# A four-element transformer kernel: the order of VectorE's work between two layers at the end of each attention

### What is the reference?

```python
x = L0_attn_x                                              # (4, 512, 128)
x = _layernorm(x + _L0_attn_ref(x, ...), axis=-1)          # x1
x = _layernorm(x + _L0_ffn_ref(x, gate_w, w1, w2, w3), axis=-1)   # x2
x = _layernorm(x + _L1_attn_ref(x, Wq, Wk, Wv), axis=-1)   # x3
x = _layernorm(x + _L1_ffn_ref(x, W1, b1, ...), axis=-1)   # y
# _L0_ffn_ref
logits = xf @ gate_w.T
...
h = silu(einsum('td,edh->teh', xf, w1)) * einsum('td,edh->teh', xf, w3)
out = einsum('te,ted->td', cw, einsum('teh,ehd->ted', h, w2))
# _L1_ffn_ref
hidden = x @ W1 + b1
q = hidden + quantum_phase * (w_imag * sin(theta + hidden * 0.1)) * 0.1
return relu(q) @ W2 + b2
```

### What was edited?

On VectorE the end of the attention of element b is put in another order: x1_stats, x1_lower and x1_scaled of the last tile come before the last attend1 and the norm_x3 stages of prev. values_in of b+1 comes before x1_lower(b, 1), and the part_rest calls come behind it. The first three stages of norm_x3 stand just before the expert tiles, the last one behind the product of tile 0, and the second part_rest calls behind that; only then comes the copy of the gate's logits. The transposes of x3 move from tile 0 to tile 2, hidden1 from tiles 1 to 4 to tiles 3 to 6, the angles likewise, and the sines from tile 7 to 8; the output stays at tiles 13 to 16. ScalarE takes x1T ahead of the second parts. The work space of part_rest moves from silu to uT, the keep_clock matmuls go from 12 and 4 to 8 and 2, tile 7 of w3 goes from bank 6 to bank 3, and GpSimd adds b2 to x3 ahead of the residual of b+1.

```diff
...
 DOWN_BANKS = (5, 6, 7, 4)
 
 W1_BANKS = [(0, 2, 7, 4)[m % 4] for m in range(NM)]
-W3_BANKS = [(1, 3)[m % 2] if m < 7 else (3, 6, 1)[m % 3] for m in range(NM)]
+W3_BANKS = [(1, 3)[m % 2] if m < 8 else (3, 6, 1)[m % 3] for m in range(NM)]
 W1_BEFORE = [max([k for k in range(m) if W1_BANKS[k] == W1_BANKS[m]], default=None) for m in range(NM)]
 W3_BEFORE = [max([k for k in range(m) if W3_BANKS[k] == W3_BANKS[m]], default=None) for m in range(NM)]
 
...
 Z_AT = (12, 18)
 OUT_TILES_AT = 15
 
-FILL = (12, 4)
+FILL = (8, 2)
 LAST = B - 1
 HALVES = ((0, 1), (2, 3))
 TAIL_BANKS = ((0, 1, 2, 3), (5, 6, 7, 4))
...
 LN_STAGES = 4
 X3_EARLY = 3
 OUT_AT = 17
-SIN_AT = 7
+SIN_AT = 8
 N_VEC = 4 * NF + E + 4
 
 
...
         sel_q = sel[:, 0:n_q].bitcast(BF16).rearrange("p (a h r) -> p a h r", a=PARTS, h=NH)
         sel_k = sel[0:KV, n_q:n_q + n_k].bitcast(BF16).rearrange("p (a h r) -> p a h r", a=PARTS, h=H)
         uT = sb("uT", [P, NT, S])
+        rest = (uT[:, 0, :], uT[0:KV, 1, :])
         rden0 = sb("rden0", [P, NT, NH])
         att = sb("att", [P, NT, D])
         attn = sb("attn", [P, NT, D])
...
         lgs = sb("lgs", [P, NT])
         cw = sb("cw", [P, NT, E])
         silu = sb("silu", [P, 3, S])
-        rest = (silu[:, 1, :], silu[0:KV, 2, :])
         spare = sb("spare", [P, 3])
 
         res = sb("res", [P, NT, D])
...
                 root(b, 0, var_x1, root_x1, Z_BATCHES, 2)
                 if back:
                     root(b - 1, 1, var_x3, root_x3)
+                if back:
+                    residual_x3(b - 1)
                 if more:
                     residual_x(b + 1)
                 if back:
-                    residual_x3(b - 1)
                     root(b - 1, 1, var_y, root_y)
 
             element(0, True, False)
...
                         act.wait_ge(qk_out, 16 * 2 * PARTS * (b - 1))
                     sc.activation(dst[:, a, :], src, ACT.Identity, bias=bias).then_inc(act_part, 1)
                 else:
-                    act.wait_ge(dve_part, 3 * b + 1 + which)
+                    act.wait_ge(dve_part, 3 * b + which + (1 if first(b) else 2))
                     sc.activation(dst[:, a, :], rest[which], ACT.Copy).then_inc(act_part, 1)
 
             def max_rows(b, t=None):
...
                 if more:
                     part(b + 1, 1, 0)
                 x1_hi_out(b, 1)
+                x1T_out(b, 0)
+                x1T_out(b, 1)
                 if more:
                     part(b + 1, 0, 1)
                     part(b + 1, 1, 1)
-                x1T_out(b, 0)
-                x1T_out(b, 1)
                 for m in range(NM):
-                    if more and m in (1, 2):
-                        act.wait_ge(dve_qk, 2 * b + 2 + m)
                     silus(b, m)
-                    if back and m == 0:
+                    if back and m == 2:
                         x3_out(prev)
-                    if back and 1 <= m < 1 + NF:
-                        hidden1_out(prev, m - 1)
+                        if more:
+                            act.wait_ge(dve_qk, 2 * b + 4)
+                    if back and 3 <= m < 3 + NF:
+                        hidden1_out(prev, m - 3)
                     if back and m == SIN_AT:
                         for f in range(NF):
                             sines(prev, f)
-                    if back and SIN_AT + 3 <= m < SIN_AT + 3 + NF:
-                        rectify(prev, m - SIN_AT - 3)
+                    if back and SIN_AT + 2 <= m < SIN_AT + 2 + NF:
+                        rectify(prev, m - SIN_AT - 2)
                     if m == 6:
                         gate_tanh(b)
                 load_table(ACT.Exp, 1)
...
                 if W1_BEFORE[m] is not None:
                     pe.wait_ge(act_silu, NM * b + W1_BEFORE[m] + 1)
                 elif m == 1 and more:
-                    pe.wait_ge(dve_part, 3 * b + 5)
+                    pe.wait_ge(dve_part, 3 * b + 6)
                 elif m == 3:
                     pe.wait_ge(dve_lg, 2 * b + 1)
 
...
                 if W3_BEFORE[m] is not None:
                     pe.wait_ge(dve_hid, NM * b + W3_BEFORE[m] + 1)
                 elif m < 2 and more:
-                    pe.wait_ge(dve_part, 3 * b + (4, 6)[m])
+                    pe.wait_ge(dve_part, 3 * b + (5, 4)[m])
                 elif m >= 2 and back:
                     pe.wait_ge(act_h1, NF * b)
                 split3(ps[:, W3_BANKS[m], :], up_hi[1][:, m, :], up_lo[1][:, m, :],
...
                     experts_up(b, m, more, back)
                     if m == 1:
                         gate(b)
-                    if back and m == 0:
+                    if back and m == 2:
                         transpose_x3(prev)
-                    if back and 1 <= m < 1 + NF:
-                        hidden1(prev, m - 1)
-                    if back and SIN_AT + 6 <= m < SIN_AT + 6 + NF:
-                        output1(prev, m - SIN_AT - 6)
+                    if back and 3 <= m < 3 + NF:
+                        hidden1(prev, m - 3)
+                    if back and SIN_AT + 5 <= m < SIN_AT + 5 + NF:
+                        output1(prev, m - SIN_AT - 5)
                 if first(b):
                     pe.wait_ge(w_down_in, 16 * 2 * E)
 
...
                     probs_out1(prev, 2)
                 z_scaled(b, 2)
                 x1_scaled(b, 1)
+                x1_stats(b, 2)
+                x1_lower(b, 0)
+                x1_scaled(b, 2)
                 if has_back:
                     attend1(prev, 2)
-                    norm_x3(prev, 0)
-                    norm_x3(prev, 1)
-                x1_stats(b, 2)
-                x1_lower(b, 0)
-                if has_back:
-                    norm_x3(prev, 2)
-                x1_scaled(b, 2)
+                if more:
+                    values_in(b + 1)
+                x1_lower(b, 1)
                 if more:
                     part_rest(b + 1, 0, 1)
-                x1_lower(b, 1)
-                if more:
                     part_rest(b + 1, 1, 1)
-                    values_in(b + 1)
-                    part_rest(b + 1, 0, 2)
-                    part_rest(b + 1, 1, 2)
                 if has_back:
-                    norm_x3(prev, 3)
+                    for k in range(LN_STAGES - 1):
+                        norm_x3(prev, k)
                 for m in range(NM):
                     expert_hidden(b, m)
                     if m == 0:
+                        if has_back:
+                            norm_x3(prev, LN_STAGES - 1)
+                        if more:
+                            part_rest(b + 1, 0, 2)
+                            part_rest(b + 1, 1, 2)
                         gate_choice(b, 0)
-                        if has_back:
-                            x3_lower(prev)
-                    if has_back and 2 <= m < 2 + NF:
-                        angle(prev, m - 2, 0)
-                        angle(prev, m - 2, 1)
+                    if m == 2 and has_back:
+                        x3_lower(prev)
+                    if has_back and 4 <= m < 4 + NF:
+                        angle(prev, m - 4, 0)
+                        angle(prev, m - 4, 1)
                     if has_back and SIN_AT <= m < SIN_AT + NF:
                         activate(prev, m - SIN_AT)
                     if 2 <= m < 6:
```

### What does the profiler show before the change?

How to read it: one execution, slowest core, us unless ns; L and a number is a source line. 1 busy time by engine, 2 the same in 40 slices (tenths; PEclk the granted TensorE clock), 3 DMA queues, 4 the chain that set the end, 5 groups by cost and what they waited for, 6 DMA issues and landing times.

```text
span 537.9 us, 8582 instructions
## 1 busy us (share of the span) xinstructions
PE 490.9 (91%) x3333; PEld 363.9 (68%) x3341; DVE 365.0 (68%) x897; ACT 249.9 (46%) x405; POOL 81.8 (15%) x110
## 2 busy tenths in 40 slices
PE   7986897999999988999999989999999979989975
PEld 4773234888984446888874457879864477879865
DVE  5378855657985676848975586758965567553577
ACT  3573475442018756731027756640037736630364
POOL 7064042000002321000002220000002220000111
PEclk9988999999999999999999989999999999999999
DMA  2630000610000005001000005000000000000000
GB/s 86 256 100 3 2 2 13 134 21 1 1 5 1 0 14 125 12 0 41 1 5 1 0 24 125 1 19 2 1 5 1 0 2 1 1 19 1 2 1 20
DMA packets 13264, 14.11 MB, mean 26 GB/s; under 512 B 2481, under 2 KB 12152, under 8 KB 13008
## 3 DMA queue, kind: packets, MB, share of 16 engines
q1 hardware_dynamic: 12680, 10.68, 8.0%
q0 software_dynamic: 544, 2.88, 1.4%
HBM read 10.84 MB, written 2.52 MB: 25 GB/s over the span
## 4 chain that ended last, share of the span: by engine, by line
PE 66%; DVE 19%; ACT 7%; issue 4%; POOL 3%; DMA 1%; SPq 0%; POOLq 0%; DVEq 0%; ACTq 0%
PE ps L1159 11%; DVE negmax L1544 7%; PE ps L949 7%; PE ps L951 7%; PE ps L950 7%; PE ps L1093 6%; PE ps L1067 5%; PE ps L995 4%; ACT hidT L704 3%; PE ps L991 2%; PE ps L1251 2%; PE ps L1225 2%; POOL ln_s L583 1%; DVE nparts L1555 1%; PE ps L1018 1%
## 5 line engine op out<-in xcount | busy, mean ns | idle before, releaser
L1544 DVE TENSOR_REDUCE negmax<-ps 128x2 f32<-128x768 f32 (+3 forms) x88 | 97.9, 1126 | 21.1 <-PE ps L995 19.3
L704 ACT ACTIVATE hidT<-ps 128x1024 f32<-128x1024 f32 x80 | 79.0, 1030 | 50.6 <-PE ps L1067 50.4
L1159 PE MATMUL ps<-down,hidT 128*128 128x128 f32 x768 | 98.5, 276 | 1.6 <-DVE hidT L1652 1.6
L1159 PEld LDWEIGHTS ps<-down,hidT 128*128 128x128 f32 x768 | 94.8, 191 | 3.3 <-DVE hidT L1652 2.0
L1652 DVE TENSOR_TENSOR hidT<-silu,ps 128x512 f32<-128x512 f32 x88 | 59.5, 685 | 43.2 <-PE ps L951 30.4
L735 ACT ACTIVATE silu<-ps 128x512 f32<-128x512 f32 x88 | 52.1, 598 | 48.8 <-PE ps L951 48.6
L583 POOL TENSOR_TENSOR ln_s<-ln_s,power 128x1 f32<-128x1 f32 (+2 forms) x33 | 23.8, 721 | 326.1 <-DVE ln_s L1491 249.7
L949 PE MATMUL ps<-x_hi,up_hi 128*128 128x512 f32 x176 | 70.9, 403 | 0.0
L951 PE MATMUL ps<-x_hi,up_lo 128*128 128x512 f32 x176 | 69.0, 392 | 0.0
L950 PE MATMUL ps<-x_lo,up_hi 128*128 128x512 f32 x176 | 68.8, 391 | 0.0
L995 PE MATMUL ps<-kstack,qstack 96*128 96x128 bf16 (+3 forms) x256 | 57.6, 306 | 4.0 <-DVE hidT L1652 2.6
(11 more groups left out here) (252 smaller groups left out, 738.2 us busy)
## 6 DMA issues: line engine op xcount, KB each, us to landing
qstack<-q_scr SPq DMA_DIRECT2D x9, 384.0 KB
hidT<-in_L_ffn_w POOLq DMA_DIRECT2D x2, 1408.0 KB, 11.6
down<-in_L_ffn_w SPq DMA_DIRECT2D x4, 320.0 KB, 3.8
q_scr<-qparts SPq DMA_DIRECT2D x9, 128.0 KB
xin<-in_L_attn_x SPq DMA_DIRECT2D x4, 256.0 KB, 4.6
kstack<-k_scr SPq DMA_DIRECT2D x27, 32.0 KB
out<-y SPq DMA_DIRECT2D x3, 256.0 KB, 2.3
f<-in_L_ffn_W SPq DMA_DIRECT2D x2, 256.0 KB, 8.9
```

The source lines that it names most:

```text
L704: sc.activation(probs[:, slot(n), :].rearrange("p (a n) -> p a n", a=2), ps[:, pair:pair + 2, :], ACT.Exp, scale=SCALE0).then_inc(act_exp, 1)
L1159: last = mm(ps[:, DOWN_BANKS[t], cols(e)], hidT[:, EXPERT_TILES[e][j], cols(t)], down[:, e * (FULL + 1) + j, :], start=(e == 0 and j == 0) ...
L1544: ve.tensor_reduce(negmax[:, qt, h0:h0 + 2 * hn].rearrange("p (a h) -> p a h", a=2), ps[:, pair:pair + 2, 0:hn * n].rearrange("p a (h n) - ...
```

### What were the times without the change?

| | |
|---|---|
| Time, median of 3 (lowest to highest) | 540.97 us (540.84 to 544.09) |
| Profiled execution: its time, its span | 539.63 us, 537.9 us |
| PE busy in the span | 490.9 us (91%) |
| DVE busy | 365.0 us (68%) |
| ACT busy | 249.9 us (46%) |
| POOL busy | 81.8 us (15%) |
| Chain that ended last | PE 66%, DVE 19%, ACT 7%, issue 4% |

### What was predicted before the run?

The prediction took TensorE, standing still only for short VectorE waits, to set the pace where the change acts. It summed 3.9 + 0.7 + 1.6 = 6.2 us to 534.7 us, between 530.5 and 539.5 us.

### Did it help?

New time over old: 0.9876, so faster.

| | before | after |
|---|---|---|
| Time, median | 540.9 us | 533.05 us |
| Ratio | | 0.9876 (95%: 0.9838 to 0.9915) |
| Profiled execution: its time, its span | 539.63, 537.9 us | 532.85, 531.1 us |
| PE busy | 490.9 us | 489.3 us |
| DVE busy | 365.0 us | 366.9 us |

A forecast was written before the change was run, and what follows sets the result against it.

The forecast's parts named there:

- x1 first: Attention's end: x1's last residual add and first expert tile move up 1.2 us in three elements, 0.3 in element 0: 3.9 us.
- What bounds the kernel: Where the change acts, TensorE, busy for 91% of the span, sets the pace and stands still only for short VectorE waits.
- element 0, where 0.3 us was counted: Attention's end of element 0: the first expert tile was to come 0.3 us sooner, part of the 3.9 us.
- The half of the fill: Attention's end: only 8 fill records, 1.06 us, remain, named as one reason the first expert tile moves up.
- The low clock of element 2: Attention's end, element 2: the fill took 1.91 us against 1.06; without the wait ahead of it, 0.7 us gained.
- x3 later: Expert tiles: x3 and its low part needed two tiles later; 4.0 us of waits go, 2.4 given back, 1.6 net.
- Given back: Elements 1 and 2: about 0.8 us each waiting for the gate's copy, 0.4 each for x3's low part; 2.4 us.
- The step that the gain reaches the end: Remaining tiles, sines and output keep their distances and TensorE orders what follows, so the gain should reach the end.
- The way to slower: Halved fill drops the clock at every attention's end; new waits eat the gain: near 545 us; slower by over 1%: 0.06.

### Why was the prediction right in its time and wrong in its shares?

The prediction gave 534.7 us (530.5 to 539.5) and faster by over 1%; the change took 533.05 us against 540.9, a ratio of 0.9876 (0.9838 to 0.9915). The main cause of the gain is VectorE's timing at the attention's end: x3 of the older element, which TensorE asked for behind the first expert tile, is asked for two tiles later. With that move alone the kernel took 534.27 us, a ratio of 0.9898. The other half, the last tile of x1 ahead of x3's statistics, is slower alone (547.42 us, 1.0157), because without the move TensorE waits up to 4.8 us for x3. With both, TensorE starts the experts 1.4 us sooner and finds x3 ready. What x1 first adds to the move is small. Two stretches show it at full clock: from the scaling of the last attention tile to the first expert matmul, and on to y's residual add. They are 6.41 and 36.06 us before, 6.40 and 33.70 us with the move alone and 5.00 and 34.54 us with both. So in an element like 1 or 2 the move takes off 2.37 us, and x1 first another 0.56 us. By the times of whole runs it can't be told from nothing, since the two intervals (0.9864 to 0.9932 and 0.9838 to 0.9915) overlap.

- What bounds the kernel: TensorE stands still there only for VectorE, the prediction said. It holds: TensorE's busy time is 490.9 us before and 489.3 after, and the span fell by 6.8 us.
- x1 first, put at 1.2 us in each of three elements: the stretch from the scaling of the last attention tile to the first expert matmul went from 6.41 to 5.00 us in element 1, so 1.41 us. In element 3 it went only from 6.40 to 6.16 us, since a low clock fell on it in that profile (a granted clock of 0.68 of 2.4 GHz over 4 us).
- This step failed for element 0, where 0.3 us was counted: the stretch is 5.94 us before and 5.93 after. The low part of x1's last tile was not held up by the part of q there; it comes 5.51 us behind the attention's scaling before and 5.50 after.
- The half of the fill (the matmuls whose result is not used), named as one reason why the first tile moves up, gave nothing: with the fill put back in the changed kernel that stretch is 5.00 and 4.99 us in elements 1 and 2, and with the fill cut alone the kernel took 540.57 us, a ratio of 1.0030 (0.9987 to 1.0074). It may even cost something together with the new order: the first experts of element 0 ran at a low clock in both traces that have the new order and half the fill, and in none of the other five. With the fill put back the changed kernel took 530.53 us, but its interval (0.9770 to 0.9868) overlaps that of the change, so this is not shown.
- The low clock of element 2, counted as 0.7 us of gain: it did go from there, and that stretch fell from 7.22 to 5.00 us, 0.8 us more than in element 1. But most of it was no loss to begin with: TensorE, being late, waited less for x3 behind it, so that both stretches together took 42.58 us in element 2 before and 42.47 in element 1, only 0.1 us more. And in the changed kernel's profile low clock shows in the first experts of element 0, where 1.57 us were lost, and at the attention's end of element 3. So this step failed: low clock was gone from one place and seen in two others, and the term should have widened the range, not been added to the sum.
- x3 later, put at 1.6 us net (4.0 us of waits gone, 2.4 given back): this term was mis-sized. From the first expert tile to y's residual add the three elements take 36.06, 35.36 and 34.44 us before and 34.54, 34.54 and 33.68 after: 3.1 us net. With the move alone 33.70 us is reached, so 4.8 us is to be had there. The list of waits showed 4.0 of it, because in element 2 the slow clock filled the time in which TensorE would have waited. Given back is 34.54 - 33.70 = 0.84 us in each of elements 1 and 2, so 1.7 us and not 2.4; of the 0.84 us, 0.71 stand ahead of tile 3, which starts 1.07 us behind the transposes of x3 and not 0.36 because it waits for the gate's copy (0.8 was put), and 0.13 ahead of x3's first hidden block, right behind x3's low part (0.4 was put).
- What the prediction did not see: it left out GpSimd's new order. With the next element's residual made ahead of adding b2 to x3 again, x3's scaling takes 2.07 us in place of 1.12, and elements 1 and 2 lose 0.97 us each. That small part of the change guards 1.9 us of the 6.8 by these stretches; the whole kernel took 534.88 us without it, a ratio of 0.9923 whose interval (0.9895 to 0.9952) overlaps that of the change.
- The step that the gain reaches the end holds: behind y's residual add both kernels take 33.8 us to the next split of the maxima and 63.9 us to the end.
- The way to slower, a clock that falls at every attention's end for want of fill, did not come about: elements 1 and 2 of the changed kernel ran there at full clock, and element 0 too until its first experts. Element 3 ran there at a low clock, but that began ahead of the fill: eight matmuls at 428.03 us took 1.91 us (1.06 before), and the fill starts at 430.67.

So the total came out right partly by luck. x1 first was put at 3.9 us, of which 1.4 in each of elements 1 and 2 and next to nothing in elements 0 and 3 was got; x3 later was put at 1.6 us, where it is 3.1; and the 1.57 us lost in element 0 were nearly made up by 1.4 us elsewhere that no run ties to the change.

### What carries over to other kernels?

When two pieces of work share one in-order engine and feed a third, moving one ahead can just move the wait to the other: here it paid only once the consumer of the other was moved back as well (547.42 us without that, 533.05 with it). Work out where the wait goes, not only where it leaves. Ask at the same time what the neighbour engine will run during the moved operation, since its order may decide what the operation costs. And sum by stretches between fixed points rather than by a list of waits, which hides what a slow clock or another wait covers.

### What did the runs show of the hardware?

GpSimd's 128x512 add holds up VectorE's tensor_scalar on SBUF tiles: four scalings of 128x128 take 1.12 us alone and 2.07 us when the add, of 1.29 us, has started 0.08 us ahead of them, and the add is not longer for it. The first of the four alone takes the delay; the other three take 0.33 us each. From the changed kernel with GpSimd's old order:

```profile
204.41 1.29 POOL L566 TENSOR_TENSOR xres<-xin,bo_r 128x512 f32<-128x512 f32 x1
204.49 1.30 DVE L1495 TENSOR_SCALAR x<-res,mv,ln_s 128x128 f32<-128x128 f32 x1 [0.50 <-POOL ln_s L583]
```

One such scaling in element 0 shows it too, at 1.28 us in place of 0.35, in the kernel before:

```profile
90.83 1.26 POOL L566 TENSOR_TENSOR xres<-xin,bo_r 128x512 f32<-128x512 f32 x1
90.90 1.28 DVE L1515 TENSOR_SCALAR x<-att,mv,ln_s 128x128 f32<-128x128 f32 x1 [0.20 <-POOL ln_s L583]
```

In both cases VectorE's operation ends 0.09 us behind GpSimd's. So VectorE does not run slower all through but stands until GpSimd's operation ends. The Trainium skill says this in "SBUF — State Buffer", section "Who interferes with whom": tensor_scalar can enter, where its operands allow it, a mode that takes the port pair shared with GpSimd, and whoever comes first keeps it for the whole instruction. These runs agree, with the 1.30 us for the first scaling and 0.33 for those behind it.

The new order of GpSimd does not do away with this but moves it to where it costs less. In element 1 of the changed kernel the same add stands behind the addition of b2, and a comparison for the gate's choice (0.22 us in elements 0 and 3) takes 0.67 us and ends 0.09 us behind it:

```profile
207.94 1.27 POOL L566 TENSOR_TENSOR xres<-xin,bo_r 128x512 f32<-128x512 f32 x1
...
208.63 0.67 DVE L1621 TENSOR_TENSOR cmp<-lg 128x64 f32<-128x64 f32 x1
```

The granted clock at the attention's end does not follow the wait alone. Behind the same wait of 1.22 us for x1, element 1 went on at the full 2.4 GHz and element 2 at 1.2 GHz in the kernel before; with x3 later alone it was the other way round. There the low clock cost 0.8 us between the attention's scaling and the first expert tile. In the kernel before 0.7 us of that came back in a shorter wait for x3; with x3 later alone nothing came back, and y's residual add came 1.5 us later (41.59 us from the scaling in element 1, 40.10 in element 2).
